# Row sums split ahead of z21, identity adds and right-hand splits moved, and another order of the last three chunks, in an fp32 Strassen-Winograd kernel

## The chip, the cores and the metric

One core of one Trainium2 chip. The metric is device microseconds for one execution. The kernel before took 1533.48, 1533.49 and 1534.52 us in three timed runs, median 1533.49 us.

## The reference

```python
# x: 128 x 128 x 1024 fp32 (batch b, channel c, time t); two conditions and adapters picked per batch
x = x + einsum('bct,bcd->bdt', x, cond_weights[itok_B_1_198])            # 128x128 per batch, mixes channels
H = einsum('btd,od->bto', x, W)                                         # 1024x1024, mixes time
delta = einsum('btr,bor->bto', einsum('btd,brd->btr', x, A[i]), Bm[i]) * scalings[i]   # rank 16 per batch, i = itok_B_0_6
x = x + H + delta
```

The result is (identity + condition weights) on the channels, applied to z = x (identity + W) plus the low-rank term on the time axis. The kernel computes z first, one batch after the other, and then multiplies it by the condition matrix ("final").

## The kernel before, in words

Two batches make a pair, p = 0 to 63. The product of a pair (2 x 128 rows) with the 1024 x 1024 matrix is done as a 2 x 2 block product by Strassen-Winograd: seven products of 128x512 blocks, one of which (the product with B21, "P2") is itself cut into seven small ones ("small products"; `group_1` and `group_2`, 128x256 each). Every fp32 operand is split into a high part (ScalarE casts to fp32r) and a low part (VectorE subtracts the high part), and each product is three matmuls: high-high, high-low, low-high. The right-hand sides' parts stay in SBUF from the start on; the left-hand sides' parts are made anew for each pair.

Pairs 0 to 3 are written out (`first_pair`, `pair_1`, `pair_2`, `pair_3`); from pair 4 on an even and an odd pair alternate (`even_pair`, `odd_pair`), in a loop over two pairs. On TensorE the loop runs to the end; on ScalarE, VectorE and GpSimd the last two pairs stand behind it. All engines follow program order; semaphores (`wait_ge`) hold an instruction until its data is there, and what is behind it on that engine with it.

What each engine does, with the names that the profile shows:

- TensorE (PE): `product` (L471, banks a_ps, b_ps), `small_product` (L482, d_ps and c_ps), `xa_product` (L491), `low_rank` (L498), `final` (L506 to L508: one chunk of z times the condition matrix, into out_ps). In an even pair: product 0, final z12 of the pair before, xa, `group_1` (needs A12's, then S1's, then S2's low part), product 1 with final z21 of the pair before in its middle, product 2, `group_2`, low rank, product 4, product 5 with final z11 in its middle, low ranks, final z22.
- ScalarE (ACT): high parts of the left sums (`x_high` L847, small ones `y_high` L859, x_hi), of z (`z_high` L918, `z21_high` L904), of the small right-hand sides (`small_high` L876), copies out of PSUM (`take_m1`, `take_m5`, `take_u2`, `out_copy` L929).
- VectorE (DVE): the low parts (`x_low` L1213, `y_low` L1219, `z_low` L1324, `z21_low` L1278, `small_low` L1224), sums of PSUM and SBUF (`z_sum` L1317, `sum_z21_odd` L1273, `add_p1_p6` and others), other copies out (`out_copy` L1375).
- GpSimd (POOL): left sums of the next pair (`left_sums_1`, `left_sums_2`, L1613 to L1626, x_sum), row sums S1 to S4 of the small products (`y_sums_1` L1641 and L1643, `y_sums_2`, y_sum), the identity added to the condition weights (`wc_eye` L1656) and their low part (`wc_low` L1661).
- SyncE (SP): the queue of loads and stores. x of pair p+2 is loaded when pair p's splits are done, condition weights when the low part of those before is made.

z of a pair comes out in four chunks z11, z22, z12, z21. z21 needs P2, made two pairs at a time, so it is put together late: z21 of an odd pair (in p2_b) by `sum_z21_odd` in the next even pair. For the very last pair the chunks end in the order z11, z22, z12, z21; z21 is cut in two halves, one copied out by VectorE and stored by SyncE, one by ScalarE.

In pairs 2 and 3 the first and second half of the small right-hand sides are made too; the second half (T3, T2, T1, N4: `n4_quarter`, `n4_sum`, `small_high(4..7)`, `small_low(4..7)`) is first read by `group_1` of pair 5.

## Time and profile before

| | |
|---|---|
| median of three timed runs | 1533.49 us |
| the profiled execution's own time | 1538.08 us |
| its span, first to last instruction | 1536.0 us |
| TensorE busy | 1515.9 us, 99% |
| VectorE, ScalarE, GpSimd busy | 75%, 49%, 44% |
| mean granted TensorE clock | 0.996 of full speed |
| DMA, 16 engines | 152 GB/s mean |

The profiled execution is 4.59 us longer than the median, and 2.08 us of it lie outside the span. Matmuls are pipelined: a 128x512 one is shown as 0.39 us long though one starts every 0.227 us, and a 128x256 one as 0.28 us though one starts every 0.12 us. So an idle of TensorE in the profile is shorter than the time lost; the distance between two starts tells it. A wait is named by line and by what ended last before it. Times in the rows are microseconds from the span's start.

### The profile page before, as it was taken

To read this page: it belongs to the slowest core of one execution; us is meant where nothing else is said; L and a number is where in the kernel's file an instruction comes from. 1 tells how busy PE (TensorE), PEld (TensorE's weight loads), DVE (VectorE), ACT (ScalarE), POOL (GpSimd) and SP (SyncE) were. 2 spreads that over 40 slices of the span, in tenths; PEclk is the share of its full clock that TensorE was granted. 3 is DMA by queue.
4 is the path that set the end of the run, shared out by engine and by line. 5 is a ranking of instruction groups with operands and counts; after the bars stand their busy time and mean duration, and the time that the engine had idled before them with its cause. 6 is when DMAs were issued, how large, how long until landed. Compare 5 with 4: busy or idle time off the path is not lost.

```text
span 1536.0 us, 34810 instructions
## 1 busy us (share of the span) xinstructions
PE 1515.9 (99%) x9592; PEld 1293.4 (84%) x9592; DVE 1153.2 (75%) x1817; ACT 757.1 (49%) x1609; POOL 678.7 (44%) x658
## 2 busy tenths in 40 slices
PE   9999999999999999999999999999999999999998
PEld 7778888888888888888888888888888888888887
DVE  7996777777777777777777777777777777777775
ACT  6634544444444445444455445544444544454454
POOL 1154444345444454443544444544435444345441
PEclk9999999999999999999999999999999999999999
DMA  8453445544355444454444554435544445544352
GB/s 287 148 179 102 149 143 174 160 144 134 125 179 166 140 143 137 157 174 145 136 146 136 174 171 140 140 114 179 171 141 137 141 150 174 161 150 133 121 180 85
DMA packets 119525, 233.05 MB, mean 152 GB/s; under 512 B 17874, under 2 KB 50900, under 8 KB 119508
## 3 DMA queue, kind: packets, MB, share of 16 engines
q1 hardware_dynamic: 118596, 231.15, 48.4%
q10 hardware_dynamic: 912, 1.70, 0.4%
q8 instruction: 7, 0.11, 0.0%
q14 instruction: 10, 0.08, 0.0%
HBM read 164.10 MB, written 68.68 MB: 152 GB/s over the span
## 4 chain that ended last, share of the span: by engine, by line
PE 91%; DVE 6%; issue 2%; ACT 1%; DMA 0%; ACTq 0%; POOL 0%; DVEq 0%; SPq 0%; POOLq 0%
PE a_ps L471 32%; PE b_ps L471 21%; PE d_ps L482 11%; PE c_ps L482 9%; PE out_ps L506 3%; PE out_ps L507 3%; PE out_ps L508 3%; PE xa_ps L491 2%; DVE x_lo L1219 2%; PE a_ps L498 2%; PE c_ps L498 1%; PE b_ps L498 1%; DVE x_lo L1213 1%; DVE p_b L1273 1%; PE a_ps L513 0%
## 5 line engine op out<-in xcount | busy, mean ns | idle before, releaser
L471 PE MATMUL a_ps<-w_parts,x_hi 128*128 128x512 f32 x1536 | 474.1, 390 | 0.2 <-ACT m L934 0.2
L471 PEld LDWEIGHTS a_ps<-w_parts,x_hi 128*128 128x128 f32 x1536 | 288.2, 188 | 60.7 <-ACT m L934 0.6
L471 PE MATMUL b_ps<-w_parts,x_hi 128*128 128x512 f32 x1008 | 312.5, 391 | 0.8 <-DVE x_lo L1213 0.8
L471 PE MATMUL a_ps<-w_parts,x_lo 128*128 128x512 f32 x768 | 299.1, 389 | 0.0
L1213 DVE TENSOR_TENSOR x_lo<-x_sum,x_hi 128x512 fp32r<-128x512 f32 x252 | 199.7, 793 | 100.8 <-ACT x_hi L847 100.6
L1656 POOL TENSOR_TENSOR wc_raw<-wc_raw,ident 128x128 f32<-128x128 f32 x124 | 78.9, 656 | 351.3 <-DMA wc_raw<-cond_w_dram 351.3
L1219 DVE TENSOR_TENSOR x_lo<-y_sum,x_hi 128x256 fp32r<-128x256 f32 x244 | 174.7, 749 | 67.8 <-ACT x_hi L859 67.2
L471 PEld LDWEIGHTS b_ps<-w_parts,x_hi 128*128 128x128 f32 x1008 | 185.5, 189 | 36.6 <-issue 1.2
L471 PE MATMUL b_ps<-w_parts,x_lo 128*128 128x512 f32 x504 | 196.2, 389 | 0.0
L847 ACT CAST x_hi<-x_sum 128x512 fp32r<-128x512 f32 x252 | 156.6, 622 | 37.3 <-PE a_ps L471 32.1
L1626 POOL TENSOR_TENSOR x_sum<-x_raw,x_sum 128x512 f32<-128x512 f32 x61 | 79.4, 1302 | 207.6 <-DVE x_lo L1213 207.6
L471 PEld LDWEIGHTS a_ps<-w_parts,x_lo 128*128 128x128 f32 x768 | 144.2, 188 | 30.8
L859 ACT CAST x_hi<-y_sum 128x256 fp32r<-128x256 f32 x244 | 91.9, 405 | 126.7 <-PE d_ps L482 112.3
L482 PE MATMUL c_ps<-w_parts,x_hi 128*128 128x256 f32 x732 | 138.8, 286 | 7.5 <-DVE x_lo L1219 7.5
L1613 POOL TENSOR_TENSOR x_sum<-x_raw 128x512 f32<-128x512 f32 x61 | 84.0, 1377 | 132.7 <-DMA x_raw<-x_t_dram 92.4
L918 ACT CAST z_parts<-m 128x512 fp32r<-128x512 f32 x128 | 79.6, 622 | 116.3 <-DVE m L1317 113.4
L482 PEld LDWEIGHTS c_ps<-w_parts,x_hi 128*128 128x128 f32 x732 | 118.6, 192 | 14.9 <-DVE x_lo L1219 10.0
L1324 DVE TENSOR_TENSOR z_parts<-m,z_parts 128x512 fp32r<-128x512 f32 x128 | 103.8, 811 | 24.3 <-ACT z_parts L918 23.4
L471 PEld LDWEIGHTS b_ps<-w_parts,x_lo 128*128 128x128 f32 x504 | 94.8, 188 | 20.2
L1650 POOL TENSOR_TENSOR y_sum<-x_raw,y_sum 128x256 f32<-128x256 f32 x61 | 56.7, 930 | 110.2 <-DVE x_lo L1219 110.2
L482 PE MATMUL c_ps<-w_parts,x_lo 128*128 128x256 f32 x366 | 104.1, 284 | 0.0
L506 PE MATMUL out_ps<-z_parts,wc_hi 128*128 128x512 f32 x255 | 100.5, 394 | 2.7 <-DVE z_parts L1324 2.7
(166 smaller groups left out, 3018.8 us busy)
## 6 DMA issues: line engine op xcount, KB each, us to landing
b_sel<-b_scratch SPq DMA_DIRECT2D x508, 128.0 KB, 3.2
x_raw<-x_t_dram SPq DMA_DIRECT2D x63, 1024.0 KB, 5.1
out_dram<-out_a SPq DMA_DIRECT2D x128, 256.0 KB, 2.5
out_dram<-out_b SPq DMA_DIRECT2D x127, 256.0 KB, 2.0
a_sel<-a_t_dram SPq DMA_DIRECT2D x128, 128.0 KB, 4.5
wc_raw<-cond_w_dram SPq DMA_DIRECT2D x128, 64.0 KB, 1.9
arena<-w_t_dram SPq DMA_DIRECT2D x4, 512.0 KB, 7.2
x_raw<-x_t_dram SPq DMA_DIRECT2D x4, 256.0 KB, 6.0
```

What stands on the lines that cost most here:

```text
L471: mm = nc.tensor.matmul(bank[:, :], lhs[home[s]][:, t], w_parts[s][:, v, k, :], start=OPENS[s] and k == 0 and v == 0 and lhs is x_hi, stop ...
L482: mm = nc.tensor.matmul(bank[:, half * QUARTER:(half + 1) * QUARTER], lhs[:, t], right[v][:, k, :], start=opens and k == 0 and v == 0 and ...
L506: nc.tensor.matmul(o, wc_hi[:, j, :], zh, start=True, stop=False)
L847: nc.scalar.copy(x_hi[home(p)[s]][:, :], left(s, slot)).then_inc(y_hi_ready if s == 3 else x_hi_ready, 1)
L859: nc.scalar.copy(y_parts(n)[0], y_raw(n, g)).then_inc(y_hi_ready, 1)
L918: nc.scalar.copy(z_parts[c % 2][:, 0, :], src[:, :]).then_inc(z_hi_ready, 1)
L1213: nc.vector.tensor_tensor(x_lo[place][:, :], left(s, slot), x_hi[place][:, :].bitcast(F32), ALU.subtract).then_inc(y_lo_ready if s == 3 el ...
L1219: nc.vector.tensor_tensor(lo, y_raw(n, g), hi.bitcast(F32), ALU.subtract).then_inc(y_lo_ready, 1)
L1324: nc.vector.tensor_tensor(z_parts[c % 2][:, 1, :], src[:, :], z_parts[c % 2][:, 0, :].bitcast(F32), ALU.subtract).then_inc(z_lo_ready, 1)
L1613: nc.gpsimd.tensor_tensor(s1, a21, a22, ALU.add).then_inc(sum_ready, 1)
L1626: nc.gpsimd.tensor_tensor(s4, a12, s2, ALU.subtract).then_inc(sum_ready, 1)
L1656: op = nc.gpsimd.tensor_tensor(wc_raw[:, j, :], wc_raw[:, j, :], ident[:, :], ALU.add)
```

## The change

On all engines the work is the same but for the last pair; what changes is the order.

1. Even pairs, ScalarE and VectorE: the high and low parts of S1 and S2 come before `sum_z21_odd`, `z21_high` and `z21_low`.
2. GpSimd: `wc_eye(p)` for an even pair no longer ends the odd pair before; it stands behind `y_sums_1` of the even pair.
3. Pair 2: `z_sum` of z11 and z22 come ahead of a copy out and two `x_low`; GpSimd's left sums wait for the low part of A22 (`x_low(6)`) in place of `add_p6`.
4. Pair 4 is written out: the last `n4_sum` and the splits of T3, T2, T1, N4 move from pair 3's end into it.
5. The end: the last pair's second low rank and final z11 are put in the middle of product 5; z21 is summed, split into x_hi[3] and x_lo[3] and multiplied into d_ps as one chunk before z12; z12 comes last, in two halves, both copied out by VectorE; z21 is copied out and stored by ScalarE. TensorE's loop ends two pairs earlier, and these stand behind it.

```diff
 # VectorE (ScalarE alike)
-            def even_pair(p, i):
+            def even_pair(p, i, first=False):
                 y_low(A12_, i, 0)
-                sum_z21_odd(p, i)
                 y_low(S1_, i, 0)
                 y_low(S2_, i, 0)
+                sum_z21_odd(p, i)
                 z21_low(p - 1, p2_b[:, :])
...
+                if first:
+                    n4_sum(3)
                 add_p1_p6(i, 0)
...
+                if first:
+                    small_low(4)
+                    small_low(5)
                 x_low(2, p + 1, 0)
                 z_sum(p, Z11, bank, i=i)
+                if first:
+                    small_low(6)
...
                 x_low(0, p + 1, 0)
+                if first:
+                    small_low(7)
                 z_low(p, Z22, bank)
 # VectorE, pair_2
-                out_copy(p - 1, Z21)
-                x_low(2, p + 1, 0)
-                x_low(0, p + 1, 0)
                 z_sum(p, Z11, bank, i=i)
                 z_sum(p, Z22, bank)
+                out_copy(p - 1, Z21)
                 z_low(p, Z11, bank)
                 add_p1_p7(i, 0)
                 z_low(p, Z22, bank)
-                x_low(1, p + 1, 0)
+                x_low(2, p + 1, 0)
+                x_low(0, p + 1, 0)
...
 # GpSimd
-                pool.wait_ge(p2_added, 3)
+                pool.wait_ge(x_lo_ready, at_pair(p) + made(p)[6] + 1)
                 left_sums_1(p + 1, 0, i)
...
             def even_pair(p, i):
                 y_sums_1(i, 0)
+                wc_eye(p)
                 left_sums_1(p + 1, 0, i)
...
 # TensorE, the end
-                product(5, p, 0, lambda: final_z11(p))
-                pe.wait_ge(z_sum_ready, 3 * p + 2)
-                low_rank(a_ps[1], 1, 1).then_inc(lr1_done, 1)
+                if last:
+                    product(5, p, 0, last_mid)     # low_rank and final_z11 between its halves
...
+            pe.wait_ge(z_lo_ready, 4 * NP - 1)
+            zh, zl = x_hi[3][:, :], x_lo[3][:, :]
+            nc.tensor.matmul(d_ps[:, :], wc_hi[:, 1, :], zh, start=True, stop=False)
...
-            final(NP - 1, Z12)
-            pe.wait_ge(out_diag_ready, 2 * NP)
-            for h, bank in enumerate((out_ps[1], d_ps)):
+            pe.wait_ge(out_diag_ready, 2 * NP - 1)
+            for h, bank in enumerate((out_ps[0], c_ps)):
```

VectorE at the start of an even pair (shown for pair 62, which stands behind the loop; x_lo3 is A12's low part, x_lo4<-y_sum are S1's and S2's, p2_b holds z21). Before:

```order
L1219 TENSOR_TENSOR x_lo3<-x_raw1,x_hi3 128x512
L1273 TENSOR_TENSOR p2_b<-a_ps1,p2_b 128x512
L1219 TENSOR_TENSOR x_lo4<-y_sum,x_hi4 128x256 x2
L1278 TENSOR_TENSOR z_parts1<-p2_b,z_parts1 128x512
L1375 COPY out_b<-out_ps0 128x512
```

and now:

```order
L1249 TENSOR_TENSOR x_lo3<-x_raw1,x_hi3 128x512
L1249 TENSOR_TENSOR x_lo4<-y_sum,x_hi4 128x256 x2
L1303 TENSOR_TENSOR p2_b<-a_ps1,p2_b 128x512
L1308 TENSOR_TENSOR z_parts1<-p2_b,z_parts1 128x512
L1405 COPY out_b<-out_ps0 128x512
```

The sum of z21 went behind the two row sums' low parts.

VectorE from pair 4's A22 split on, in the kernel after (arena<-arena,n4_raw is the last n4_sum, L1254 the splits of T3, T2, T1):

```order
L1249 TENSOR_TENSOR x_lo4<-x_raw0,x_hi4 128x256
L1324 TENSOR_TENSOR arena<-arena,n4_raw 128x512
L1265 TENSOR_TENSOR m1<-d_ps,m1 128x512
L1267 TENSOR_TENSOR m1<-d_ps,m1 128x256
L1273 TENSOR_TENSOR p2_b<-d_ps,p2_b 128x256
L1405 COPY out_b<-out_ps1 128x512
L1243 TENSOR_TENSOR x_lo1<-x_sum3,x_hi1 128x512
L1254 TENSOR_TENSOR x_lo6<-n4_raw,x_hi6 128x512
L1254 TENSOR_TENSOR x_lo5<-n4_raw,x_hi5 128x512
L1243 TENSOR_TENSOR x_lo2<-x_sum1,x_hi2 128x512
```

and the same stretch of an even pair before:

```order
L1219 TENSOR_TENSOR x_lo4<-x_raw0,x_hi4 128x256
L1235 TENSOR_TENSOR m1<-d_ps,m1 128x512
L1237 TENSOR_TENSOR m1<-d_ps,m1 128x256
L1243 TENSOR_TENSOR p2_b<-d_ps,p2_b 128x256
L1375 COPY out_b<-out_ps1 128x512
L1213 TENSOR_TENSOR x_lo1<-x_sum3,x_hi1 128x512
L1213 TENSOR_TENSOR x_lo2<-x_sum1,x_hi2 128x512
```

Three instructions were added between A22's split and x_lo2; two more (T1's and N4's split) follow behind z_sum of z11 and in front of z_low of z22.

TensorE at the very end, from the last pair's product 5 on (b_ps is its bank, d_ps the bank of z21, out_ps0 and c_ps those of z12's halves), now:

```order
L471 MATMUL b_ps<-w_parts5,x_lo1 128x512
L498 MATMUL a_ps1<-b_sel1,xa_t1 128x512
L506 MATMUL out_ps0<-z_parts0,wc_hi 128x512
...
L471 MATMUL b_ps<-w_parts5,x_hi1 128x512 x2
...
L506 MATMUL out_ps1<-z_parts1,wc_hi 128x512
...
L821 MATMUL d_ps<-x_hi3,wc_hi 128x512
...
L830 MATMUL out_ps0<-z_parts0,wc_hi 128x256
...
L830 MATMUL c_ps<-z_parts0,wc_hi 128x256
```

and before:

```order
L471 MATMUL b_ps<-w_parts5,x_lo1 128x512
...
L498 MATMUL a_ps1<-b_sel1,xa_t1 128x512
...
L506 MATMUL out_ps1<-z_parts1,wc_hi 128x512
...
L506 MATMUL out_ps0<-z_parts0,wc_hi 128x512
...
L814 MATMUL out_ps1<-z_parts1,wc_hi 128x256
...
L814 MATMUL d_ps<-z_parts1,wc_hi 128x256
```

The low rank now stands between product 5's halves, and z12's two halves behind z21's one chunk.

## Rows read from the trace of the kernel before

**Rows 1.** Waits of TensorE: engine line <- releaser: us in total, times, longest.

```profile
PE c_ps L482 <- DVE x_lo L1219: 7.5, 12, 0.7
PE a_ps L498 <- DVE m L1317: 1.3, 1, 1.3
PE b_ps L471 <- DVE x_lo L1213: 0.8, 1, 0.8
```

**Rows 2.** Timeline of TensorE, four starts of group_1: start, us, engine, line, operands [idle before].

```profile
168.19 0.50 PE L482 MATMUL d_ps<-w_parts,x_hi 128*128 128x256 f32 x2
...
214.91 0.50 PE L482 MATMUL d_ps<-w_parts,x_hi 128*128 128x256 f32 x2
...
309.19 0.50 PE L482 MATMUL d_ps<-w_parts,x_hi 128*128 128x256 f32 x2
...
310.81 0.50 PE L482 MATMUL c_ps<-w_parts,x_hi 128*128 128x256 f32 x2 [0.64 <-DVE x_lo L1219]
...
356.85 0.50 PE L482 MATMUL d_ps<-w_parts,x_hi 128*128 128x256 f32 x2
```

**Rows 3.** Timeline of VectorE, ScalarE and GpSimd around the wait at 310.81.

```profile
307.89 0.68 DVE L1273 TENSOR_TENSOR p_b<-a_ps,p_b 128x512 f32<-128x512 f32 x1
309.65 1.44 DVE L1219 TENSOR_TENSOR x_lo<-y_sum,x_hi 128x256 fp32r<-128x256 f32 x2 [1.08 <-ACT x_hi L859]
311.01 0.68 DVE L1278 TENSOR_TENSOR z_parts<-p_b,z_parts 128x512 fp32r<-128x512 f32 x1
...
308.69 0.62 ACT L904 CAST z_parts<-p_b 128x512 fp32r<-128x512 f32 x1 [3.09 <-DVE p_b L1273]
...
306.35 1.07 POOL L1643 TENSOR_TENSOR y_sum<-y_sum,x_raw 128x256 f32<-128x256 f32 x1
```

**Rows 4.** GpSimd's wait for the weights; x's load issued between 198 and 202 (KB, us to landing).

```profile
210.04 1.37 POOL L1656 TENSOR_TENSOR wc_raw<-wc_raw,ident 128x128 f32<-128x128 f32 x2 [10.28 <-DMA wc_raw<-cond_w_dram]
...
x_raw<-x_t_dram SPq DMA_DIRECT2D x1, 1024.0 KB, 4.9
```

**Rows 5.** Timeline of GpSimd, VectorE and TensorE (final z11) in pair 2.

```profile
76.37 1.39 POOL L1613 TENSOR_TENSOR x_sum<-x_raw 128x512 f32<-128x512 f32 x1 [3.73 <-DVE p_b L1243]
82.89 1.18 POOL L1661 TENSOR_TENSOR wc_lo<-wc_raw,wc_hi 128x256 fp32r<-128x256 f32 x1
...
79.40 1.77 DVE L1213 TENSOR_TENSOR x_lo<-x_sum,x_hi 128x512 fp32r<-128x512 f32 x1
...
87.59 0.39 PE L506 MATMUL out_ps<-z_parts,wc_hi 128*128 128x512 f32 x1
```

**Rows 6.** TensorE in pair 4, a final z21 of pair 6, and a stretch's clock.

```profile
117.77 0.50 PE L482 MATMUL d_ps<-w_parts,x_hi 128*128 128x256 f32 x2 [2.07 <-DVE x_lo L1219]
...
125.77 0.39 PE L506 MATMUL out_ps<-z_parts,wc_hi 128*128 128x512 f32 x1
...
172.55 0.39 PE L506 MATMUL out_ps<-z_parts,wc_hi 128*128 128x512 f32 x1
...
120.00:122.00 2.00, 2.00 (x10) 2.00 (x11) 1.82 (x4) 1.56 (x5) 1.32 (x2) 0.50 0.38 139
```

**Rows 7.** VectorE and TensorE near the end of pair 6.

```profile
178.65 1.23 DVE L1213 TENSOR_TENSOR x_lo<-x_sum,x_hi 128x512 fp32r<-128x512 f32 x1 [1.39 <-ACT x_hi L847]
185.19 1.14 DVE L1324 TENSOR_TENSOR z_parts<-m,z_parts 128x512 fp32r<-128x512 f32 x1
...
186.52 0.39 PE L506 MATMUL out_ps<-z_parts,wc_hi 128*128 128x512 f32 x1
```

**Rows 8.** The end: TensorE, VectorE and ScalarE's queue.

```profile
1527.28 0.39 PE L498 MATMUL a_ps<-b_sel,xa_t 128*128 128x512 f32 x1
1529.79 0.47 PE L506 MATMUL out_ps<-z_parts,wc_hi 128*128 128x512 f32 x1 [1.44 <-DVE z_parts L1324]
...
1527.58 0.69 DVE L1317 TENSOR_TENSOR u<-b_ps,u 128x512 f32<-128x512 f32 x1 [1.43 <-PE b_ps L471]
...
1533.56 0.39 ACTq L1178 DMA_DIRECT2D out_dram<-out_b  x1
```

More of the change, by code:

```diff
@@ L454, in _ @@
             store(B - 1, Z22)
-            sp.wait_ge(out_cross_ready, 2 * NP - 1)
-            store(B - 2, Z12)
-            sp.wait_ge(last_ready[0], 1)
-            sp.dma_start(out[B - 1:B, :, 0:QUARTER].rearrange("b c t -> (b c) t"), out_sb[Z21][:, 0:QUARTER]
-                         ).then_inc(stored[Z21], 16)
+            for h in range(2):
+                sp.wait_ge(last_ready[h], 1)
+                sp.dma_start(out[B - 2:B - 1, :, HALF + h * QUARTER:HALF + (h + 1) * QUARTER]
+                             .rearrange("b c t -> (b c) t"), out_sb[Z12][:, h * QUARTER:(h + 1) * QUARTER]
+                             ).then_inc(stored[Z12], 16)
             for c in range(4):
-                sp.wait_ge(stored[c], 16 * (NP + 1 if c == Z21 else NP))
+                sp.wait_ge(stored[c], 16 * (NP + 1 if c == Z12 else NP))
         @block.tensor
@@ L1121, in even_pair @@
                 x_high(5, p, 1, i)
+                if first:
+                    for n in range(4, 7):
+                        small_high(n)
                 wc_high(p)
@@ L1164, in _ @@
             pair_3(3, 1)
-            with act.Fori(2, NP // 2 - 1) as i:
+            even_pair(4, 2, first=True)
+            odd_pair(5, 2)
+            with act.Fori(3, NP // 2 - 1) as i:
                 even_pair(2 * i, i)
@@ L1169, in _ @@
             odd_pair(NP - 1, NP // 2 - 1, last=True)
-            z21_high(NP - 1, p2_b[:, :])
+            act.wait_ge(z21_ready, NP - 3)
+            act.wait_ge(small_done, at_small(NP // 2, 0))
+            nc.scalar.copy(x_hi[3][:, :], p2_b[:, :]).then_inc(z_hi_ready, 1)
+            act.wait_ge(final_done, 4 * NP - 3)
+            for h in range(2):
+                cols = slice(h * QUARTER, (h + 1) * QUARTER)
+                act.wait_ge(z_sum_ready, 3 * NP + h)
+                nc.scalar.copy(z_parts[0][:, 0, cols], u2[:, cols]).then_inc(z_hi_ready, 1)
             out_copy(NP - 1, Z22)
-            out_copy(NP - 1, Z12)
-            act.wait_ge(final_done, 4 * NP + 1)
+            act.wait_ge(final_done, 4 * NP - 1)
             act.wait_ge(stored[Z21], 16 * (NP - 1))
-            nc.scalar.copy(out_sb[Z21][:, QUARTER:HALF], d_ps[:, 0:QUARTER]).then_inc(last_ready[1], 1)
-            act.wait_ge(last_ready[1], 1)
-            act.dma_start(out[B - 1:B, :, QUARTER:HALF].rearrange("b c t -> (b c) t"),
-                          out_sb[Z21][:, QUARTER:HALF]).then_inc(stored[Z21], 16)
+            nc.scalar.copy(out_sb[Z21], d_ps[:, :]).then_inc(out_cross_ready, 1)
+            act.wait_ge(out_cross_ready, 2 * NP - 1)
+            act.dma_start(out[B - 1:B, :, 0:HALF].rearrange("b c t -> (b c) t"), out_sb[Z21]
+                          ).then_inc(stored[Z21], 16)
         @block.vector
@@ L1511, in pair_3, with even_pair @@
                 z_low(p, Z12, bank)
-                n4_sum(3)
                 dve.wait_ge(m1_ready, p + 1)
                 nc.vector.memset(p2_b[:, :], 0.0).then_inc(p2_cleared, 1)
-                for n in range(4, 8):
-                    small_low(n)
-            def even_pair(p, i):
+            def even_pair(p, i, first=False):
                 bank = a_ps[0]
                 y_low(A12_, i, 0)
-                sum_z21_odd(p, i)
                 y_low(S1_, i, 0)
                 y_low(S2_, i, 0)
+                sum_z21_odd(p, i)
                 z21_low(p - 1, p2_b[:, :])
@@ L1543, in even_pair @@
                 x_low(0, p + 1, 0)
+                if first:
+                    small_low(7)
                 z_low(p, Z22, bank)
@@ L1580, in _ @@
             pair_3(3, 1)
-            with dve.Fori(2, NP // 2 - 1) as i:
+            even_pair(4, 2, first=True)
+            odd_pair(5, 2)
+            with dve.Fori(3, NP // 2 - 1) as i:
                 even_pair(2 * i, i)
```

77 lines of the change are left out of this document (52 added, 25 removed).

## The prediction

> **What bounds the kernel now.** I read the table of busy shares, TensorE's waits, then its timeline at each wait, and last the other engines at the same moments. TensorE is busy nearly all the time, so time can come only from its few waits and from what they cost beside their idle. Its longest group of waits is for VectorE's low parts of the row sums, in front of the bank c_ps: 7.5 us in 12 [rows 1]. One is in pair 4, so 11 lie in the 29 even pairs of the steady part. What one costs is read between starts of `group_1`: a clean double pair takes 214.91 - 168.19 = 46.72 us, one with the wait 356.85 - 309.19 = 47.66, so 0.94 us, 0.30 more than the idle of 0.64 that the row shows, since the idle begins only when the last matmul has run through [rows 2]. The reader should see that this is all or nothing.
>
> Why it waits: ScalarE had `z21_high` ahead of S1's and S2's high parts and stood 3.09 us until VectorE had summed z21 (307.89 to 308.57). VectorE in turn stood 1.08 us for S1's high part and finished both low parts at 309.65 + 1.44 = 311.09, while TensorE, idle for 0.64 us before 310.81, wanted the first by 310.17 [rows 2, 3]. The raw sums had been there since 306.35 + 1.07 = 307.42 [rows 3]. Nothing but the order kept them back.
>
> **The change part by part.**
>
> *Row sums first, all even pairs.* No instruction is added. ScalarE can split S1 and S2 as soon as A12 is split, and VectorE does both low parts where it now sums z21, from about 307.9. Two of them take 1.44 us when GpSimd runs beside them [rows 3], so S1's ends near 308.6 and S2's near 309.4, ahead of 310.17. All 11 waits go: 11 x 0.94 = 10.3 us. Behind the moved sum on ScalarE stand now z22's copy out and `take_m1`, on VectorE z21's low part and the copies. z21 is summed until about 310.1, split by 310.8 and 311.4; before, its low part ended at 311.69 [rows 3]. So nothing behind it gets later.
>
> *Identity add moved.* GpSimd stood 10.28 us for the weights' DMA until 210.04 with the row sums queued behind it. Now these need only x, whose load is issued between 198 and 202 and lands 4.9 us later, at 203 to 207 [rows 4]. They are made 3 to 7 us earlier, inside the odd pair. I count no gain of its own: it makes the first term safe. The identity add then stands ahead of `left_sums_1`, which has to wait for x_low(1) anyhow; the weights' high part is cast only past the middle of the even pair. What the two sums do to VectorE in the odd pair is the slower rival below.
>
> *Pair 2.* TensorE waits 0.8 us for x_low(5) and 1.3 us for z22's sum [rows 1]; with 0.30 each for the refill that is 2.7 us. The first goes because GpSimd's left sums, which ran from 76.37 beside VectorE's splits, stretched x_low(5) to 1.77 us [rows 5] against 0.68 for a split of the same size alone [rows 3]; they now start after x_low(6). The second goes because two x_low and a copy no longer stand ahead of the sum. What is late next: `wc_low`, the last of GpSimd's chain, needed for final z11. The chain ran from 76.37 to 82.89 + 1.18 = 84.07 and final z11 came at 87.59, so it had 3.5 us to spare [rows 5]. Its start moves from 76.37 to about 78.6 (x_low(5)'s 79.40, brought forward by some 2 us as the splits before it shrink too, and two splits of 0.6), 2.2 later, and TensorE comes 2.7 earlier: 1.4 short, less what the chain gains by not waiting for x_low(5) in its middle and by less company. Cost 0 to 1.4 us; if VectorE's splits did not get shorter, the start would be 2 us later still and the cost 3.4. I take 0.6, between 0 and 1.4.
>
> *Pair 4.* TensorE stood 2.07 us at 117.77, then again before c_ps, and ran at the lower level: the granted clock of 120 to 122 is 0.50, that is 1.2 GHz, after an engine that had done little since 115.7 [rows 6]. From `group_1` to final z21 it took 125.77 - 117.77 = 8.00 us, in pair 6 172.55 - 168.19 = 4.36 [rows 2, 6]. So the stretch costs 3.64 + 2.07 = 5.7 us. With the second half's splits out of the way A12, S1 and S2 are split before xa is done, no wait is left there, and with no wait the clock has no reason to fall. 5.7 us.
>
> *What pair 4 gets instead.* One n4_sum and two splits in front of x_low(2), where VectorE had 1.39 us to spare [rows 7]; three at 0.6 are 1.8, so 0.4 late. Another split, 0.6, stands in front of z22's low part, which in pair 6 ended at 185.19 + 1.14 = 186.33 for a final at 186.52 [rows 7]. So this final comes 1.0 - 0.2 = 0.8 us late, 1.0 with part of a refill. Bounds: 0, if the parts find VectorE idle; all five at 1.23, the stretched split of [rows 7], are 6.2, less 1.39 and 0.19 is 4.6. I take 1.0, the nearest rows being unstretched ones.
>
> By the Trainium skill, page "SBUF — State Buffer", section on SBUF's two separate sides, a VectorE op with two SBUF inputs and a GpSimd op that reads SBUF exclude each other for a whole instruction. Here the stretched x_low is 1.09 us longer than the one alone [rows 3, 5], shorter than GpSimd's 1.39 us sum, which fits either a share or a lock met midway. By a full lock of 1.39 us on z22's low part pair 4 would cost 0.9 more and the total would be 0.9 higher.
>
> *The end.* Product 5's last matmul of the last pair started 0.23 before 1527.28, VectorE's sum began 0.30 later, TensorE waited 1.44 us for z12's split, and the last store was issued at 1533.56; the span ends 2.44 us after that [rows 8]. Now product 5 ends 0.23 later (a low rank moved into it), at 1527.51. VectorE: two half sums from 1527.8 (0.34 each, half of a full one), z21's low part to 1529.2, z12's halves to 1529.9. TensorE takes z21 at about 1529.3, three matmuls (0.8 with refill), then six halves at 0.12: last result at about 1531.0, copy 0.42, store issued at 1531.45. That is 2.1 us earlier. Bounds: 2.6 with no idle before z21; 0.9 if the nine matmuls run at the lower level (twice the 0.23 and 0.12). I take 2.1. TensorE's loop now ends two pairs earlier with straight code behind it; a gap there is bounded by 0 and by the 1.44 us that TensorE idled behind its loop before [rows 8]; I take 0, as that wait is put down to VectorE.
>
> *Sum.* 10.3 + 2.7 + 5.7 + 2.1 = 20.8, less 0.6 + 1.0 = 19.2 us. The profiled execution took 1538.1 us (span 1536.0 and 2.1 around it), so one with a profile would take 1518.9. The median is 4.6 us under the profiled time. If that is profiling, the median becomes 1514.3; if it is waits that the timed runs lack (their step of 1.03 us is near one wait's 0.94), they lose only 14.6 and come to 1518.9. I cannot tell and take the middle, 1516.5 us.
>
> **The rivals.**
>
> *The moved work in pairs 2 to 5 gives back more.* For it: VectorE is close to full in pairs 2 and 3, and z22's split had 0.19 us. Against: its idle of 1.39 us lies in front of the added splits. With the upper bound 4.6 for pair 4 (3.6 over mine) and 2 more for `wc_low`: 1516.5 + 5.6 = 1522.1.
>
> *The steady waits are not in the timed runs, or stay.* For it: the hit pairs differ from clean ones by tenths of a us, which a profile may shift; A12's own low part could be the late one. Against: the raw sums are there early. Without the first term 1533.5 - (19.2 - 10.3) = 1524.6.
>
> *Slower: row sums collide in every odd pair.* Between 203 and 207 GpSimd now makes two sums while VectorE splits z11 and z22 for TensorE's finals. They could cost these splits 1.09 us, as x_low(5) paid in pair 2 (1.77 against 0.68 alone) [rows 3, 5]. It decides when the split's spare time is under 0.43 us, for then 29 x 0.66 us eats all 19.2; with no spare time at all it is 29 x 1.09 = 31.6, and the time 1516.5 + 31.6 = 1548. Against: nothing in the odd pairs waits now, and VectorE's load at the even pair's start falls by the same ops.
>
> **How the numbers follow.** Forecast 0.72, its own range 1511.5 to 1520.5; moved work gives back 0.12; no steady term 0.10; collision 0.04; others, such as a gap at the loop's end larger than bounded, 0.02. The range 1511.0 to 1522.0 takes in the forecast's bounds and the first rival's time. About 0.2%, 3 us, is what a measurement of this kernel can tell from no change. Faster: all of the forecast and the first two rivals save a rest, 0.93. Same 0.03. Slower 0.04.
>
> **What would show it.** TensorE's waits: no group for c_ps behind VectorE's row sums; starts of `group_1` 46.7 us apart throughout. In pair 2 no wait for z22's sum, perhaps a short one at final z11 for GpSimd's `wc_low`. In pair 4 no wait at `group_1`, a clock of 1.00 throughout 118 to 126, and a wait of about a microsecond at final z22 for its low part. At the end a wait of about 1 us in front of z21's three matmuls, and the span's end about 6.4 us after product 5 (1531.45 + 2.44 - 1527.51) where it was 8.7. It would be wrong if waits appeared on final z11 or z22 in the odd pairs, if the clock still fell behind pair 3, or if the time after product 5 stayed near 8.7 us.

## Result and profile after

The changed kernel takes 1522.39 us, median of four executions (1521.90 to 1522.89), against 1533.76 us for the kernel before beside it: ratio 0.9925, 95% interval 0.9908 to 0.9942. It is 11.4 us faster. The time is 5.9 us above the forecast of 1516.5 and 0.4 above the range of 1511.0 to 1522.0. The profiled execution took 1522.38 us, the median itself. That of before took 1538.08, 4.6 us over its median, so the gap between profile and timed runs has closed with the change.

The head of the page of the changed kernel, and TensorE's waits in it (us in total, times, longest):

```profile
span 1520.6 us, 34696 instructions
...
PE 1509.4 (99%) x9592; PEld 1290.2 (85%) x9592; DVE 1185.9 (78%) x1819; ACT 755.9 (50%) x1609; POOL 670.9 (44%) x658
```

```profile
PE out_ps L506 <- DVE z_parts L1354: 2.3, 4, 1.0
PE xa_ps L522 <- POOL ident L1721: 1.5, 1, 1.5
PE out_ps L506 <- POOL wc_lo L1716: 1.2, 1, 1.2
PE d_ps L821 <- DVE x_lo L1639: 1.0, 1, 1.0
```

The group in front of c_ps, 7.5 us in 12 [rows 1], is gone, and so are z22's sum and x_low(5) of pair 2. New are the wait for `wc_lo` and one of 1.0 us for z_parts. TensorE's timeline at four starts of `group_1` answers [rows 2]:

```profile
161.87 0.50 PE L482 MATMUL d_ps<-w_parts,x_hi 128*128 128x256 f32 x2
...
208.63 0.50 PE L482 MATMUL d_ps<-w_parts,x_hi 128*128 128x256 f32 x2
...
255.32 0.50 PE L482 MATMUL d_ps<-w_parts,x_hi 128*128 128x256 f32 x2
...
302.20 0.50 PE L482 MATMUL d_ps<-w_parts,x_hi 128*128 128x256 f32 x2
```

46.76, 46.69 and 46.88 us apart: the 0.94 us steps are gone, but not all double pairs are alike. 28 of them take 1309.86 us, in the profile of before 1318.68. Pairs 2 and 4 (GpSimd, VectorE, TensorE's finals, and the granted clock, the third number from the end, of 118 to 120):

```profile
84.45 1.17 POOL L1716 TENSOR_TENSOR wc_lo<-wc_raw,wc_hi 128x256 fp32r<-128x256 f32 x1
...
85.67 0.50 PE L506 MATMUL out_ps<-z_parts,wc_hi 128*128 128x512 f32 x1 [1.15 <-POOL wc_lo L1716]
```

```profile
113.85 0.50 PE L482 MATMUL d_ps<-w_parts,x_hi 128*128 128x256 f32 x2
...
131.24 1.23 DVE L1254 TENSOR_TENSOR n_lo<-arena,n_hi 128x512 fp32r<-128x512 f32 x1
132.38 0.94 DVE L1354 TENSOR_TENSOR z_parts<-m,z_parts 128x512 fp32r<-128x512 f32 x1
...
133.38 0.50 PE L506 MATMUL out_ps<-z_parts,wc_hi 128*128 128x512 f32 x1 [1.05 <-DVE z_parts L1354]
```

```profile
118.00:120.00 2.00, 2.00 (x10) 1.67 (x9) 1.94 (x5) 0.41 (x2) 0.00 (x0) 1.00 0.00 0
```

`group_1` of pair 4 starts without the 2.07 us wait of [rows 6] and the clock stays at 2.4 GHz. In exchange final z11 of pair 2 waits 1.15 us for `wc_lo` and final z22 of pair 4 1.05 us; with the refill behind them they cost 1.4 and 1.3. The end (TensorE, VectorE's last copy, the queues of ScalarE and SyncE, the landing of the last stores in us), where [rows 8] stood:

```profile
1512.36 0.39 PE L506 MATMUL out_ps<-z_parts,wc_hi 128*128 128x512 f32 x1
...
1514.16 0.47 PE L821 MATMUL d_ps<-x_hi,wc_hi 128*128 128x512 f32 x1 [0.96 <-DVE x_lo L1639]
...
1515.90 0.41 DVE L1650 COPY out_b<-c_ps 128x256 f32<-128x256 f32 x1
...
1515.75 0.39 ACTq L1208 DMA_DIRECT2D out_dram<-out_b  x1
...
1516.01 1.66 SPq L458 DMA_DIRECT2D out_dram<-out_b  x2
```

```profile
out_dram<-out_b ACTq DMA_DIRECT2D x1, 256.0 KB, 3.9
out_dram<-out_b SPq DMA_DIRECT2D x2, 128.0 KB, 3.3
```

The last copy ends 3.95 us after product 5 (1512.36), as forecast (1531.42 - 1527.51 = 3.9). The span ends 8.24 us after product 5, not 6.4 (the page gives the span to 0.1 us, so such distances hold to about 0.05).

### The profile page after: what moved, and what is told of

Same layout as the page of the kernel before. It is cut to its first block, busy times and chain, and to the rows that moved or that the text cites. A ratio compares the mean times of both kernels' runs of the same rounds, so it can differ in the third digit from the quotient of the medians.

```text
span 1520.6 us, 34696 instructions
## 1 busy us (share of the span) xinstructions
PE 1509.4 (99%) x9592; PEld 1290.2 (85%) x9592; DVE 1185.9 (78%) x1819; ACT 755.9 (50%) x1609; POOL 670.9 (44%) x658
## 4 chain that ended last, share of the span: by engine, by line
PE 94%; DVE 2%; issue 1%; POOL 1%; SPq 0%; DMA 0%; ACT 0%; DVEq 0%; ACTq 0%; POOLq 0%
PE a_ps L471 33%; PE b_ps L471 22%; PE d_ps L482 12%; PE c_ps L482 9%; PE out_ps L506 4%; PE xa_ps L491 4%; PE out_ps L507 4%; PE out_ps L508 4%; PE a_ps L498 2%; PE c_ps L498 1%; PE b_ps L498 1%; DMA arena<-w_t_dram 0%; DVE x_lo L1243 0%; PE b_ps L513 0%; PE d_ps L513 0%
## 5 line engine op out<-in xcount | busy, mean ns | idle before, releaser
L1243 DVE TENSOR_TENSOR x_lo<-x_sum,x_hi 128x512 fp32r<-128x512 f32 x252 | 189.9, 753 | 90.1 <-ACT x_hi L863 87.0
L1249 DVE TENSOR_TENSOR x_lo<-y_sum,x_hi 128x256 fp32r<-128x256 f32 x244 | 202.7, 870 | 26.0 <-ACT x_hi L875 25.1
L1711 POOL TENSOR_TENSOR wc_raw<-wc_raw,ident 128x128 f32<-128x128 f32 x124 | 87.1, 723 | 179.8 <-DMA wc_raw<-cond_w_dram 179.8
L1668 POOL TENSOR_TENSOR x_sum<-x_raw 128x512 f32<-128x512 f32 x61 | 92.5, 1516 | 147.4 <-DVE x_lo L1243 102.9
L1354 DVE TENSOR_TENSOR z_parts<-m,z_parts 128x512 fp32r<-128x512 f32 x128 | 118.8, 928 | 23.5 <-ACT z_parts L934 22.6
L875 ACT CAST x_hi<-y_sum 128x256 fp32r<-128x256 f32 x244 | 87.7, 404 | 80.1 <-PE d_ps L482 76.2
L1678 POOL TENSOR_TENSOR x_sum<-x_raw 128x512 f32<-128x512 f32 x61 | 81.8, 1340 | 65.1 <-DVE x_lo L1243 65.1
L1696 POOL TENSOR_TENSOR y_sum<-x_raw 128x256 f32<-128x256 f32 x61 | 56.6, 928 | 118.4 <-DMA x_raw<-x_t_dram 117.0
```

Of the source, the lines that this page charges most:

```text
L875: nc.scalar.copy(y_parts(n)[0], y_raw(n, g)).then_inc(y_hi_ready, 1)
L1243: nc.vector.tensor_tensor(x_lo[place][:, :], left(s, slot), x_hi[place][:, :].bitcast(F32), ALU.subtract).then_inc(y_lo_ready if s == 3 el ...
L1249: nc.vector.tensor_tensor(lo, y_raw(n, g), hi.bitcast(F32), ALU.subtract).then_inc(y_lo_ready, 1)
L1354: nc.vector.tensor_tensor(z_parts[c % 2][:, 1, :], src[:, :], z_parts[c % 2][:, 0, :].bitcast(F32), ALU.subtract).then_inc(z_lo_ready, 1)
L1668: nc.gpsimd.tensor_tensor(s1, a21, a22, ALU.add).then_inc(sum_ready, 1)
L1678: nc.gpsimd.tensor_tensor(s3, a11, a21, ALU.subtract).then_inc(sum_ready, 1)
```

## The experiments

The kernel before ran beside each series, and each series ran on another chip: 1532.87 us (30 executions) for e1 to e4, 1538.28 for e5 to e8, 1532.33 for e9 to e12, 1533.01 for e13 to e16, 1533.03 for e17 and e18. With the four above, all 75 lie between 1528.84 and 1543.11. Times below are medians with the lowest and highest; they are best compared within a series.

### One part of the change alone: e1 to e4

e1, the row sums and the identity addition (ScalarE likewise):

```diff
                 y_low(A12_, i, 0)
-                sum_z21_odd(p, i)
                 y_low(S1_, i, 0)
                 y_low(S2_, i, 0)
+                sum_z21_odd(p, i)
...
             def even_pair(p, i):
                 y_sums_1(i, 0)
+                wc_eye(p)
                 left_sums_1(p + 1, 0, i)
```

> The kernel before with only the even pairs' row sums moved ahead of z21's sum (DVE and ACT) and POOL's identity addition moved to the start of the even pair. Theory A (the waits for the first product's bank are in every execution as in the profiled one): the loop gives back what the two traces differ by there, 1318.68 - 1309.86 = 8.8 us, so 1533.5 - 8.8 = 1524.7 us timed, and the 4.3 us between the profile of before (1538.08) and its timed median lie elsewhere. Theory B (the timed executions of before have fewer or shorter such waits than the profiled one): the gain is smaller when timed by up to those 4.3 us, about 4.5 us, 1529 us; the profile shows no group of c_ps waits in either case. The prediction's own term was 10.3 us.

Measured: 1526.02 (1525.59 to 1526.65), 6.9 us less than before, ratio 0.9958 [0.9942, 0.9974]. Seven executions lie within 1.1 us, those of before beside them within 8.4. So how many waits there are seems to be drawn anew by each execution, and the profiled one of before had drawn many; the profiles of e2 to e4 bear this out.

e2, the end alone:

```diff
-                product(5, p, 0, lambda: final_z11(p))
+                if last:
+                    product(5, p, 0, last_mid)
...
```

> The kernel before with only the new end (z21's low rank in the middle of product 5, z12 in two halves as the last chunk). Prediction's term: 2.1 us less, 1531.4. Theory B (the products and copies end earlier as forecast, but the last stores land later): about 0.3 us less, 1533.2, within 0.3 of before; in the profile the last matmul then ends some 3.1 us after product 5's end, and the span some 8.2 us after it (8.7 before, 6.4 by the prediction), with one of the last issues on SP longer than 1 us.

e3, pair 2 alone, and e4, pair 4 alone:

```diff
-                pool.wait_ge(p2_added, 3)
+                pool.wait_ge(x_lo_ready, at_pair(p) + made(p)[6] + 1)
...
```

> The kernel before with only pair 2 changed (the order of its splits on ACT and DVE, and POOL's left sums held back until x_low of product 6 is done). Prediction's term: 2.7 - 0.6 = 2.1 us less, 1531.4. Theory B (by the traces of before and after: 2.9 us of waits gone, 1.4 us of a wait of the final product for wc_low come in): 1.5 us less, 1532.0, with a wait for wc_low of 1.1 to 1.3 us in pair 2.

```diff
                 z_low(p, Z12, bank)
-                n4_sum(3)
...
-                for n in range(4, 8):
-                    small_low(n)
```

> The kernel before with only the last difference of N4 and the four small splits moved from the end of pair 3 to pair 4. Prediction's term: 5.7 - 1.0 = 4.7 us less, 1528.8. Theory B by the traces (2.1 us between the xa product and the first small product, 2.4 us in the pair itself, the row sums counted elsewhere): about 4.5 us less, 1529.0, no drop of the granted clock in pair 4. Rival C (the clock drop of pair 4, or a part of it, was in the profiled execution and not in the timed ones): 2 to 3 us less, 1531.

Measured: e2 1531.84 (1529.70 to 1535.16), e3 1531.79 (1528.06 to 1536.15), e4 1528.88 (1525.17 to 1533.05): 1.0, 1.1 and 4.0 us less. Only e4's interval [0.9966, 0.9992] leaves 1 out. Without the row sums' part the spread of before stays, so these medians say little; their profiles say more. They hold 6, 6 and 3 c_ps waits in the steady pairs, against 11 in the one of before, and 28 double pairs take 1314.81, 1315.24 and 1312.36 us against 1318.68.

### One part of the change taken away: e5 to e8

e5 is the changed kernel; e6, e7 and e8 are the changed kernel with the diffs of e2, e3 and e4 reversed.

> The changed kernel once more, on the chip of the three kernels that are to be compared with it, and as a second look at its end. It was 1522.4 us in four executions that lay within 1.0 us. Theory A (the late stores are a part of the end as it is written): the same time, the issue of z12's second half again longer than 1 us, and span end about 8.2 us after product 5's end. Theory B (how fast the last stores land differs from one execution to the next, as the 6.9 us in e2_tail's profile suggests): the end again between 6.4 and 8.3 us in the profile, and the median within 0.5 us of 1522.4.

> The changed kernel with the end as it was before. The spread of before, some 8 us between executions, is gone with the row sums, so this resolves what before with the new end alone did not. Prediction's term: 2.1 us slower than the changed kernel, 1524.5. Theory A (late stores in every execution): 0.3 to 0.5 us slower, 1522.8. Theory B (they were late in the profiled execution alone, e2_tail's shows 6.9 us against 8.5): 1.6 us slower, 1524.0.

> The changed kernel with pair 2 as it was before. Prediction's term: 2.1 us slower, 1524.5. By the traces of before and after (2.9 us of waits gone, 1.4 us of a wait for wc_low come in): 1.5 us slower, 1523.9, and the profile of this kernel has no wait for wc_low in pair 2.

> The changed kernel with the four small splits and the last difference of N4 at the end of pair 3, as before. Prediction's term: 4.7 us slower, 1527.1. Theory by e1's trace (there pair 4's period is 46.8 us with no split moved, so the row sums alone gave back the 3.6 us of that period; what the moved splits give is the 2.2 us wait at its start less the 1.3 us that they add ahead of the final product of z22): 0.9 to 1.0 us slower, 1523.4.

Measured: e5 1523.27 (1522.94 to 1524.18), 15.0 us under before in this series where the first comparison gave 11.4: before differs by 5 us between the series, the changed kernel by 0.9. e6 1524.40 (1522.90 to 1524.94), e7 1526.07 (1524.34 to 1526.45), e8 1525.82 (1523.40 to 1526.69): 1.1, 2.8 and 2.6 us slower without the part. In the profiled executions it is -0.3, 1.2 and 0.2, and e8's five fall into 1523.4 to 1523.9 and 1525.8 to 1526.7. What lies between the two clusters no profile shows; a fall of the clock in pair 4, as in e13 below, would be of that size, but is not shown here. Only e7's five all lie above e5's five; for the end and for pair 4 the ranges overlap, and no price is exact.

e5 and the others also showed that the end differs between executions of the same instructions; in those of e7 and e8 the span ended 6.9 us after product 5. Near the end the queue that the profile names `instruction`, by its name a fetch of code, can have a packet (queue: packets, MB, share), here between 1515.5 and 1516.5 of the changed kernel:

```profile
q1 hardware_dynamic: 86, 0.15, 38.6%
q8 instruction: 1, 0.02, 10.0%
```

| profiled execution | code fetch, us before span end | span end after product 5 |
|---|---|---|
| after, e5, e11 | 4.9, 4.3, 4.2 | 8.24, 7.36, 8.31 |
| e2, e7, e8, e14, e15 | 8.6, 8.6, 6.7, 8.6, 8.6 | 6.91, 6.93, 6.94, 6.94, 6.90 |
| e9, e10 | none in the last 12 | 6.93, 6.93 |
| e12, e16, e17 (with e16's order) | 4.3, 4.5, 4.8 | 7.29, 7.47, 7.89 |
| e18 (with e16's order) | 7.8 | 6.42 |

In all 14 profiles with the new end, the span ends late just where one packet of code is fetched within 5 us of it: z12's halves then take 2.6 to 3.4 us to land, else 2.3 or 2.4. In five of the six, SyncE's queue stands too. In e9, without a fetch, the same two issues take

```profile
1518.51 0.81 SPq L458 DMA_DIRECT2D out_dram<-out_b  x2
```

against 1.66 us above. This goes together in all 14, but why the fetch comes when it does is open, as is which engine's code it is; no run moved it on purpose, so it is not shown to be the cause.

The old end is not one length either: 8.7 us after product 5 in before and e1, 8.4 in e3 and e4, 8.2 in e6 and e13. Between before and e13 it is the clock. The last six matmuls of both, behind waits of the same length, 0.78 and 0.79 us (length, busy times, granted clock third from the end):

```profile
1531.50:1533.20 1.70, 1.62 (x6) 1.32 (x6) 0.61 (x2) 0.41 (x2) 0.00 (x0) 0.50 0.58 217
```

```profile
1521.40:1523.00 1.60, 0.95 (x6) 0.77 (x6) 1.02 (x3) 0.98 (x3) 0.00 (x0) 1.00 0.29 106
```

At 1.2 GHz in the one, at 2.4 GHz in the other. Against e6, the exact counterpart (8.2 us), the new end gives 1.1 us at best, as the medians of e5 and e6 do, and not 1.6.

### Row order or identity addition: e9, e10, e13

```diff
 # e9: after, the identity addition back at the end of the odd pair
-                wc_eye(p)
...
+                wc_eye(p + 1)
 # e10: after, S1 and S2 back behind z21's sum
+                sum_z21_odd(p, i)
                 y_low(S1_, i, 0)
                 y_low(S2_, i, 0)
-                sum_z21_odd(p, i)
```

> The changed kernel with POOL's identity addition back ahead of the row sums, at the end of the odd pair. The prediction counted no gain of its own for this part: the same time as the changed kernel (1522.4 and 1523.3 on two chips), no c_ps waits, executions within 1 to 2 us. Theory L (in before, a c_ps wait comes in those periods in which the weights land early and the identity addition meets x_low on VectorE, which makes z21's sum 0.6 us late; with the row sums ahead of z21's sum that lateness meets nothing that waits) expects the same. Rival (the identity's move is what removed the waits): some 7 waits of 0.94 us come back, 1529 to 1530.

> The changed kernel with the even pairs' row sums S1 and S2 back behind z21's sum on DVE and ACT; POOL's identity addition stays at its new place. Theory L: z21's sum is still late in the periods in which POOL's work meets x_low on DVE, so the c_ps waits come back in part of the periods, 3 to 11 of some 0.6 us that cost 0.94 each, 1525 to 1533 us, and the executions spread over several us again as before's do. Rival (the identity's move alone removes the waits): 1522.4 to 1523.3, within 1 us.

Measured: e9 1527.92 (1524.32 to 1529.53), e10 1522.24 (1521.63 to 1522.77). Both the prediction's step and theory L fall: with the old row order nothing is lost, with the old place of the identity addition some 5.5 us are, and the spread is back. The trace of before shows where the lateness comes from. GpSimd, then VectorE, ahead of the start of `group_1` with the wait (309.19), and VectorE ahead of a clean one (214.91):

```profile
304.24 0.89 POOL L1656 TENSOR_TENSOR wc_raw<-wc_raw,ident 128x128 f32<-128x128 f32 x2 [10.10 <-DMA wc_raw<-cond_w_dram]
305.08 1.19 POOL L1641 TENSOR_TENSOR y_sum<-x_raw 128x256 f32<-128x256 f32 x1
...
304.68 1.00 DVE L1324 TENSOR_TENSOR z_parts<-u,z_parts 128x512 fp32r<-128x512 f32 x1 [0.78 <-ACT z_parts L918]
305.60 1.22 DVE L1213 TENSOR_TENSOR x_lo<-x_sum,x_hi 128x512 fp32r<-128x512 f32 x1
306.75 1.22 DVE L1219 TENSOR_TENSOR x_lo<-x_raw,x_hi 128x512 fp32r<-128x512 f32 x1
...
210.39 0.69 DVE L1324 TENSOR_TENSOR z_parts<-u,z_parts 128x512 fp32r<-128x512 f32 x1 [0.78 <-ACT z_parts L918]
211.00 0.95 DVE L1213 TENSOR_TENSOR x_lo<-x_sum,x_hi 128x512 fp32r<-128x512 f32 x1
211.88 1.23 DVE L1219 TENSOR_TENSOR x_lo<-x_raw,x_hi 128x512 fp32r<-128x512 f32 x1
213.03 0.68 DVE L1273 TENSOR_TENSOR p_b<-a_ps,p_b 128x512 f32<-128x512 f32 x1
```

At 304.24 the weights had landed 4.95 us before `group_1`; at 210.04 [rows 4] it was 4.87. 0.08 us earlier, and GpSimd's addition is first: it takes 0.89 us, not 1.37, and VectorE loses instead, on z_low (1.00 against 0.69) and x_low (1.22 against 0.95). Its sum of z21 comes 1.30 us before `group_1` [rows 3] in place of 1.88, everything behind it 0.58 later, and c_ps waits. The 11 waits in the steady pairs of that profile all stand where the addition began 4.93 us or more ahead, the 18 clean starts where it was 4.93 or less, so some 0.01 us parts them.

The profile of e9, the fastest of its nine executions, shows what the new row order does and does not do. In three double pairs the addition began 4.94 us or more ahead, and VectorE lost as in before. The third of the rows below is the start of `group_1`, the last is final z22:

```profile
905.92 0.89 POOL L1711 TENSOR_TENSOR wc_raw<-wc_raw,ident 128x128 f32<-128x128 f32 x2 [10.14 <-DMA wc_raw<-cond_w_dram]
...
908.42 1.22 DVE L1249 TENSOR_TENSOR x_lo<-x_raw,x_hi 128x512 fp32r<-128x512 f32 x1
...
910.92 0.50 PE L482 MATMUL d_ps<-w_parts,x_hi 128*128 128x256 f32 x2
...
930.12 0.50 PE L506 MATMUL out_ps<-z_parts,wc_hi 128*128 128x512 f32 x1 [0.71 <-DVE z_parts L1354]
```

c_ps waits nowhere in it, as forecast; but in these three final z22 waits instead, and they take 47.15, 47.69 and 47.05 us (a fourth, of 47.21, came without an early landing). The new order moves the wait, it does not remove the lateness. What the slower executions of e9 wait for no profile shows.

Moved, the addition no longer has the row sums L1641 and L1643 behind it. The kernel before with that alone:

```diff
-                wc_eye(p + 1)
...
                 y_sums_1(i, 0)
+                wc_eye(p)
```

> The kernel before with only POOL's identity addition moved behind the row sums' first pair (so that POOL makes S1 and S2 inside the odd pair, and the identity addition alone stands next to the pair's end). Theory M (e9 and e10 turned theory L round: what costs is that POOL's identity addition and the two sums behind it meet DVE's z_low, x_low and the split of A12 ahead of z21's sum; the order of the row sums' splits on DVE and ACT is worth nothing by itself): the whole gain of e1, 1532.9 - 1526.0 = 6.9 us, 1525 to 1526.5 us, executions within 1 to 2 us, no c_ps wait in the profile. Rival (the gain needs both parts on the kernel before): half of it or less, 1529 to 1533, with executions spread over several us.

Measured: 1528.72 (1527.85 to 1529.59), ratio 0.9971 [0.9960, 0.9981], 4.3 us less. VectorE in it, ahead of a start at 260.98:

```profile
257.07 0.95 DVE L1213 TENSOR_TENSOR x_lo<-x_sum,x_hi 128x512 fp32r<-128x512 f32 x1
257.94 0.68 DVE L1219 TENSOR_TENSOR x_lo<-x_raw,x_hi 128x512 fp32r<-128x512 f32 x1
258.55 0.68 DVE L1273 TENSOR_TENSOR p_b<-a_ps,p_b 128x512 f32<-128x512 f32 x1
```

The split of A12 is back at 0.68 and the sum 2.43 us ahead. 28 double pairs take 1309.76 us, less than e1's 1310.87: in the steady pairs the move alone gives the whole gain. e1 is 2.7 us faster than e13 in the medians and 1.5 in the profiles; what speaks for e1 there lies in pair 4, 46.79 us against 49.66. There e13 keeps a c_ps wait of 1.13 us behind the one of 2.18, and the clock of 120 to 122 is granted at 0.58, where e1 without the second wait stays at 1.00. TensorE's stretch in e13 and in e1 (length, busy time of each engine, then granted clock, DMA share, GB/s):

```profile
120.00:122.00 2.00, 2.00 (x11) 2.00 (x12) 1.83 (x4) 1.56 (x5) 1.32 (x2) 0.58 0.39 139
```

```profile
120.00:122.00 2.00, 2.00 (x13) 1.78 (x13) 1.87 (x4) 1.95 (x7) 0.00 (x0) 1.00 0.35 128
```

### The steady pairs that stay long: e11

Two even pairs of the changed kernel, GpSimd and VectorE 12.66 us after `group_1`, where both become ready at once; the first double pair takes 46.69 us, the second 46.88:

```profile
221.29 1.30 POOL L1698 TENSOR_TENSOR y_sum<-y_sum,x_raw 128x256 f32<-128x256 f32 x1
...
221.29 0.69 DVE L1354 TENSOR_TENSOR z_parts<-m,z_parts 128x512 fp32r<-128x512 f32 x1 [0.78 <-ACT z_parts L934]
...
267.98 0.74 POOL L1698 TENSOR_TENSOR y_sum<-y_sum,x_raw 128x256 f32<-128x256 f32 x1
...
267.99 1.28 DVE L1354 TENSOR_TENSOR z_parts<-m,z_parts 128x512 fp32r<-128x512 f32 x1 [0.79 <-ACT z_parts L934]
```

One takes its own time, the other 0.56 or 0.59 us more: they mirror each other. Where VectorE is second, all behind it is 0.6 us late, past the 0.19 us that z22's low part had to spare [rows 7]. The Trainium skill, page "SBUF — State Buffer", section "SBUF: two separate sides", calls this an exclusive lock held for the whole instruction, in which the loser fully blocks. The trace agrees in the main: VectorE as winner takes 0.69 us, which is its time alone (0.68 in [rows 3]), and the loser ends 0.61 or 0.55 us behind the winner, somewhat less than its own 0.74 or 0.69.

```diff
                 pool.wait_ge(y_sum_ready, at_four(i, g) + 1)
+                if g:
+                    pool.wait_ge(z_lo_ready, 8 * i + 1)
```

> The changed kernel with one wait more on POOL: in the even pair's second set of row sums, the second sum waits until DVE's z_low of z11 is done. In the trace of the changed kernel both start at 12.66 us of the pair; where POOL goes first z_low takes 1.28 us in place of 0.69, VectorE stays 0.5 to 0.6 us later, and the final product of z22 waits some 0.15 to 0.2 us (17 of 28 periods of e5's profile are 46.87 to 46.93 us, the others 46.69 to 46.79). Theory L: VectorE always goes first, all periods 46.70 to 46.75, 2 to 3 us faster than the changed kernel, 1520 to 1521. Rival (the 0.18 us come from something else): no change, 1522.4 to 1523.3.

Measured: 1521.43 (1520.02 to 1522.18), 0.8 us under e10 of the same series and 1.0 under after, less than the 2 to 3 us expected, and the ranges overlap. In the profile 20 of 28 double pairs are 46.68 or 46.69 us, 8 still 46.88 to 46.95; another tie was left (e17).

### Repairs one by one and together: e14 to e16, e12, e17, e18

In these cuts a moved line is shown at its new place only.

```diff
 # e14: GpSimd in pair 2
                 y_sums_2(i, 0)
+                wc_low(p)
...
 # e15: VectorE in pair 4 (ScalarE's small_high(7) likewise)
                 z_low(p, Z22, bank)
+                if first:
+                    small_low(6)
...
                 x_low(1, p + 1, 0)
+                if first:
+                    small_low(7)
 # e16: VectorE at the end, z21's x_low first
+            dve.wait_ge(z_hi_ready, 4 * NP - 1)
+            dve.wait_ge(z21_ready, NP - 3)
+            nc.vector.tensor_tensor(x_lo[3][:, :], p2_b[:, :], x_hi[3][:, :].bitcast(F32), ALU.subtract
+                                    ).then_inc(z_lo_ready, 1)
             dve.wait_ge(lr12_done, NP)
```

> The changed kernel with POOL's wc_low of pair 2 ahead of its wait for x_low of product 6 (POOL stands 5.9 us idle there). If the wait of the final product of z11 for wc_low is a cost of its own: 1.4 us faster, 1521.0 to 1521.9, and no such wait in the profile. Rival (another wait of pair 2 takes its place): less than 0.5 us. The prediction had this wait at 0.6 us.

> The changed kernel with the small splits 6 and 7 of pair 4 behind z_low of z22 on DVE, and 7 behind x_high(1) on ACT. If the wait of the final product of z22 is a cost of its own: 1.3 us faster, 1521.1 to 1522.0, pair 4's period 46.8 to 47.0 us in place of 48.02. Rival (pair 5's first product of the second row sums then waits for the splits): no gain. The prediction had this wait at 1.0 us.

> The changed kernel with DVE's x_low of z21 ahead of the sums of z12's halves at the end. Theory: z21's matmuls start 1.1 us earlier and the last copy ends 0.6 us earlier; the span ends 6.3 us after product 5's end where no code fetch lies within 5 us of the end (6.9 in e2, e7 to e10), and 7.3 to 7.7 where one does (7.4 to 8.3 in after, e5, e11); timed 0.6 to 1.0 us faster than the changed kernel. Rival (the last stores land when the fetch is done, whatever the copies do): no gain.

Measured: e14 1521.75 (1520.70 to 1523.38), its wait gone and pair 4 starting at 112.41 instead of 113.85; e15 1521.69 (1520.68 to 1521.87), pair 4 down from 48.02 to 46.78; e16 1523.30 (1523.01 to 1523.48), no gain, though its span ended 7.47 us after product 5 with a code fetch at 4.5. The two waits are costs of their own, 1.4 and 1.2 us in the profiles; the medians are 0.6 and 0.7 us under after's and 1.6 under e16's of the same series. The third repair saves 0.8 in the profile beside after's, and the median does not show it.

e12 has e11, e14, e15 and e16 together. e17 adds to e12 a wait of GpSimd that settles the tie it left, and e18 to e17 a later identity addition:

```diff
 # e17
                 left_sums_2(p + 1, 0)
+                pool.wait_ge(x_lo_ready, at_pair(p + 1) + made(p + 1)[2] + 1)
                 wc_low(p)
 # e18
                 y_sums_1(i, 0)
-                wc_eye(p)
                 left_sums_1(p + 1, 0, i)
+                wc_eye(p)
```

> The changed kernel with four repairs of what the prediction had too small or not at all: POOL's second row sum waits for z_low as in e11 (2.5 us), wc_low of pair 2 ahead of the wait for x_low on POOL (the 1.4 us wait of final z11), the small splits 6 and 7 of pair 4 behind z_low of z22 (the 1.3 us wait of final z22), and at the end DVE's x_low of z21 ahead of the sums of z12's halves (z21's matmuls then start 1.1 us earlier, the last copy 0.6 us earlier, and z21's store is further ahead of the last two). Theory: 5 to 6 us faster than the changed kernel, 1517 to 1518, with no PE wait above 0.5 us from pair 2 to the end. Rival (each repair only shifts the wait to the next late operation): less than 3 us.

> The kernel of e12 with one wait more on POOL: wc_low of the even pair waits for DVE's x_low of product 2 of the next pair. In e12's profile 8 of 28 periods are still 46.89 us: there the weights landed so that POOL's identity addition went first (0.88 us instead of 1.85), POOL was 0.25 us early, and wc_low started at 10.44 us of the pair, 0.02 us ahead of x_low, which then took 1.27 us in place of 0.83. If that tie is what is left: all 28 periods 46.69 us, 1.5 us faster than e12, 1517 to 1517.5. Rival (the lateness comes from the identity addition itself): the same as e12, 1518.1 to 1519.1.

> The kernel of e17 with POOL's identity addition behind the first two of the left sums of the even pair. The weights then land some 5 us before they are needed and no longer decide which of the two engines goes first at the pair's start; POOL's order is the same in every period. If the landing is the source of the spread: all periods alike to 0.05 us, executions within 0.5 us (apart from the end), 1517 or less. Rival (the identity addition, now later, delays the sums behind it or the cast of the weights): a wait of the final product of z11 or longer periods, slower than e17.

Measured: e12 1518.67 (1518.10 to 1519.10), short of the 1517 to 1518 expected; e17 1516.41 (1515.97 to 1516.94), e18 1515.58 (1515.43 to 1516.11), ratio to before 0.9886 [0.9869, 0.9902]. e18's page and its waits:

```profile
span 1513.4 us, 34785 instructions
...
PE 1506.4 (100%) x9592; PEld 1291.1 (85%) x9592; DVE 1175.4 (78%) x1819; ACT 760.7 (50%) x1609; POOL 641.7 (42%) x658
```

```profile
PE xa_ps L522 <- POOL ident L1722: 1.5, 1, 1.5
PE out_ps L506 <- DVE z_parts L1353: 1.2, 3, 0.5
PE out_ps L830 <- DVE z_parts L1644: 0.3, 1, 0.3
```

In both, all 28 double pairs are 46.68 or 46.69 us, 1307.2 together, 2.6 less than after's. e18's median is 0.8 us under e17's, but its profiled end had no code fetch near and e17's had (6.42 against 7.89 us), so these two runs do not tell what the later identity addition is worth.

## Why the prediction missed, step by step

The 5.9 us are 3.5 in the sum (1522.38 in the profile against 1518.9) and 2.4 from taking the middle. Between the two profiles the kernel gained 3.9 us up to `group_1` of pair 4 (4.2 forecast), 2.4 in pair 4's double pair (2.6), 8.8 in the 28 behind it (10.3), 0.3 from there to the end (2.1) and 0.3 outside the span. So the steps that failed are the one to the timed runs, the end and, with a wrong cause, the steady pairs.

1. **The row sums' term, 10.3 us.** In the profile the 28 double pairs give 8.8. What is missing is mostly the uneven pairs: even the 28 of e17 are only 11.5 under before's. The reading of the c_ps waits was right (0.94 each, all or nothing).
2. **"I count no gain of its own" for the identity addition.** This step was wrong in kind: the move alone gives the gain of the steady pairs (e13, e10). The row order takes the wait away from c_ps, as forecast, but where the weights land early final z22 then waits (e9); in pair 4 it gave 2.9 us, a fallen clock among them (e13 and e1). "Nothing but the order kept them back" took ScalarE's stand behind z21's sum for the cause; the sum itself was late, and the lateness came from GpSimd. The same trace showed it just ahead of the rows that were read: x_low and A12's split stretched to 1.2 us (305.60 and 306.75). That the changed kernel lost its c_ps waits as forecast is in part luck: the change held the step that was priced at nothing.
3. **The step to the timed runs.** Of the two readings offered, the runs bear out the second: the timed executions lack waits of the profiled one. The changed kernel's profiled execution takes its median, so profiling by itself adds nothing, and the profiles of e2, e3 and e4, faster executions, hold 6, 6 and 3 waits for 11. The hint was there, 1538.08 above all the timed runs. Taking the middle cost 2.4 us.
4. **Pair 2.** The 2.7 us went, but the wait for `wc_low` took 1.4 where 0.6 was taken: the upper end of the bound.
5. **Pair 4.** The forecast holds: no wait at the start, clock at 1.00, a wait at z22 of 1.05 us that costs 1.3 against 1.0 (the split in front took 1.23 us where 0.6 was taken; the full lock, priced at 0.9 more, would have made it 1.9). But 3.6 of the 5.7 us went with the row sums' part alone (e1: 46.79 us for 50.42), so the parts overlap and do not add up one by one. And some 2.3 of it is the fallen clock, which is not in every execution: e2, with both waits and the clock at 1.00, took 48.08 us for this pair.
6. **The end, 2.1 us.** The operations came as worked out, to 0.05 us. The term left out the stores: "2.44 us after that" was read where two halves of 128 KB were last. Now z21's 256 KB go with them, the halves take 2.4 us without a code fetch and up to 3.4 with one. It also took 8.7 us for the one length of the old end, which is 8.2 to 8.7 in six profiles. So 1.6 us at best against the profile of before (8.72 less 6.93 and the 0.23 by which product 5 ends later), 1.1 against e6's, 0.3 in the profile after.
7. **The rivals.** "Moved work gives back more" came nearest in time, 1522.1, mostly by luck: a fifth of its reason is there (the two new waits are 1.1 us over their terms, where it had 5.6). "The steady waits are not in the timed runs" was right in part: fewer were in them, but those that were went. Nothing collided in the odd pairs: the slower rival is refuted by double pairs of 46.69 us.

## What to carry to other kernels

Where two engines can shut each other out, look for pairs of instructions that start almost together: here such a tie fell either way from one double pair to the next, in one place by a DMA that landed 0.08 us earlier, and one wait that fixes the order took 1.8 us off 28 double pairs (profiles of e12 and e17). When a profiled execution is longer than all timed ones, count its rare waits and a fallen clock as drawn, and price the change by the smaller gain. An end is not priced until its last stores are, with what goes beside them.
